# Splat attention: a query strip of its own for the first map, and score products over 32 rows

## The diff under test

The first map reads a second query strip, `plain_strip`, instead of the common one. ScalarE fills it from the same PSUM bank right behind the common strip, with a scale of one number per partition: 1 on the 16 rows of a head, 0 on the 16 rows of features. The first map's products now contract over all 32 rows of a strip, 16 of which are zero on the side of the queries. VectorE makes the column of ones and zeros once with the other constants.

```diff
+            plain_strip = sb("plain_strip", [P, 3, T])
+            plain_rows = sb("plain_rows", [P, 1])
...
-            def strip_rows(j, m):
-
-                return slice(STRIP * j, STRIP * j + (DH1 if kind == "splat" and not m else STRIP))
+            def queries_of(m, s):
+
+                return plain_strip[:, s % 3, :] if kind == "splat" and not m else strip["q"][:, s % strip["q"].shape[1], :]
...
-                rows = strip_rows(j, m)
+                rows = slice(STRIP * j, STRIP * (j + 1))
...
-                queries = strip["q"][:, s % strip["q"].shape[1], :]
+                queries = queries_of(m, s)
...
-                    queries = strip["q"][:, s % 3, :]
+                    queries = queries_of(m, s)
                 keys = strip["k2" if m and kind == "differential" else "k"][:, s % 3, :]
-                rows = strip_rows(j, m)
...
                     last = nc.scalar.copy(target[:, s % target.shape[1], :], bank)
+                    if kind == "splat" and what == "q strip":
+                        if s == 0:
+                            after(act, minus_made, 2)
+                        last = nc.scalar.activation(plain_strip[:, s % 3, :], bank, ACT.Copy, scale=plain_rows[:, 0:1])
...
                 link(nc.vector.tensor_reduce(picked[:, :, :], here, axis=AX.X, op=ALU.max))
+                link(nc.vector.tensor_reduce(plain_rows[:, :], picked[:, 0, :], axis=AX.X, op=ALU.max))
```

## The computation

```python
std_out = out_proj(softmax(where(mask, scores, neg)))
gauss = exp(-0.5 * sum(diff * diff, -1) / scales ** 2)
dirp = tanh(einsum('bhsnd,hnd->bhsn', diff, dirn))
splat_attn = einsum('bhin,bhjn->bhij', amp_b * qg, kg) + directional_strength * einsum('bhin,bhjn->bhij', amp_b * qg * qd, kg * kd)
gsa_scores = scores + position_sensitivity * splat_attn
gsa_out = out_proj(softmax(where(mask, gsa_scores, neg)))
return (1.0 - blend) * std_out + blend * gsa_out
```

## The kernel as it stood

| what | before |
|---|---|
| time, median of 3 runs | 3735.81 us (3734.43 to 3746.81) |
| the profiled execution's own time | 3743.37 us |
| its span | 3741.7 us |
| mean granted TensorE clock | 0.935 |
| TensorE busy | 3553.9 us (95%) |
| VectorE busy | 1748.4 us (47%) |
| ScalarE busy | 1090.5 us (29%) |

### Its profile

One profiled execution on the slowest core, in us unless ns is written; L12 is line 12 of the kernel. 1 busy time (PEld: TensorE's weight loads), 2 busy tenths in 40 slices (PEclk: granted clock), 3 DMA queues, 4 the chain that ended last, 5 costly groups with the idle time before them and its releaser, 6 DMA issues. The chain is left out here.

```text
span 3741.7 us, 59202 instructions
## 1 busy us (share of the span) xinstructions
PE 3553.9 (95%) x23550; PEld 2146.0 (57%) x23550; DVE 1748.4 (47%) x5751; ACT 1090.5 (29%) x2235; POOL 258.4 (7%) x311
## 2 busy tenths in 40 slices
PE   8999999997999998799999988999989998899998
PEld 5666666664656565466566654444446665444444
DVE  4454544444556462555454523333336554333333
ACT  2333333331345353144444431000003443100000
POOL 0000000001021121011010010000000000000000
PEclk9999999997899997789897879999998998999999
DMA  2111111110000000000000010122210001112221
GB/s 70 44 43 46 45 44 44 46 44 18 1 2 2 2 2 1 23 1 2 1 2 1 2 55 11 32 45 32 33 21 1 2 2 55 11 32 45 32 33 31
DMA packets 32865, 89.64 MB, mean 24 GB/s; under 512 B 6005, under 2 KB 9717, under 8 KB 30329
## 3 DMA queue, kind: packets, MB, share of 16 engines
q1 hardware_dynamic: 29160, 76.38, 8.8%
q0 software_dynamic: 3472, 9.97, 0.9%
HBM read 67.33 MB, written 2.10 MB: 19 GB/s over the span
## 5 line engine op out<-in xcount | busy, mean ns | idle before, releaser
L2117 DVE CUSTOM_DVE_ANT_0 splat_added<-bank,strip_mask 128x384 f32<-128x384 f32 (+3 forms) x512 | 231.3, 488 | 237.9 <-PE bank L1771 236.4
L2117 DVE CUSTOM_DVE_ANT_0 differential_added<-bank,strip_mask 128x384 f32<-128x384 f32 (+3 forms) x512 | 231.9, 487 | 154.6 <-PE bank L1771 148.3
L1771 PE MATMUL bank<-splat_k_strip,splat_q_strip 32*128 32x128 f32 (+7 forms) x1024 | 296.4, 522 | 6.6 <-DVE splat_tops L2117 6.6
L1800 PE MATMUL bank<-splat_q_strip,splat_k_strip 16*128 16x512 f32 (+7 forms) x1024 | 293.4, 492 | 0.0
L1771 PE MATMUL bank<-differential_k_strip,differential_q_strip 32*128 32x512 f32 (+3 forms) x1024 | 268.0, 492 | 11.5 <-DVE differential_q_rows L2117 10.7
L1800 PE MATMUL bank<-differential_top_strip,differential_k_strip 32*128 32x512 f32 (+3 forms) x1024 | 272.8, 481 | 0.0
L587 DVE COPY big_pT<-bank 128x128 f32<-128x128 f32 (+3 forms) x256 | 125.5, 490 | 311.3 <-PE bank L420 310.2
L1876 ACT ACTIVATE splat_pT<-bank 128x512 f32<-128x512 f32 (+1 forms) x384 | 189.6, 524 | 250.1 <-PE bank L1800 247.9
L1789 PE MATMUL bank<-strip_eye,strip_future 32*128 32x32 bf16 x5120 | 255.6, 175 | 0.8 <-ACT differential_pT L1876 0.2
L2641 ACT ACTIVATE moe_silu<-bank 128x512 f32<-128x512 f32 x64 | 38.2, 597 | 739.0 <-PE bank L2536 739.0
L397 PE MATMUL bank<-x_normed_T,big_w 128*128 128x512 f32 x512 | 246.1, 604 | 0.7 <-ACT x_normed_T L241 0.7
(11 more groups left out here) (379 smaller groups left out, 6499.9 us busy)
## 6 DMA issues: line engine op xcount, KB each, us to landing
big_w<-in_big_w SPq DMA_DIRECT2D x64, 449.0 KB, 3.2
moe_w<-in_moe_w SPq DMA_DIRECT2D x16, 1248.0 KB, 5.4
moe_rep<-moe_softT SPq DMA_DIRECT2D x128, 128.0 KB
big_wo<-in_big_wo POOLq DMA_DIRECT2D x64, 128.0 KB, 2.3
moe_sw<-in_moe_shared SPq DMA_DIRECT2D x2, 1088.0 KB, 5.2
out<-x_resid SPq DMA_DIRECT2D x1, 2048.0 KB, 7.5
x_resid<-in_x POOLq DMA_DIRECT2D x1, 1536.0 KB, 8.2
x_resid<-in_x SPq DMA_DIRECT2D x1, 512.0 KB, 3.9
```

Of the source, the lines that this page charges most:

```text
L1771: last = nc.tensor.matmul(bank[:, at:at + (i + 1) * P], queries[rows, i * P:(i + 1) * P], keys[rows, 0:(i + 1) * P], start=True, stop=True)
L1800: last = nc.tensor.matmul(bank[:, at:at + T - i * P], keys[rows, i * P:(i + 1) * P], queries[rows, i * P:T], start=False, stop=True, skip_ ...
L2117: last = nc.vector.tensor_tensor_reduce(scratch, bank[:, at:at + width], mask[:, T - width:T], 1.0, -3e38, ALU.add, ALU.max, top)
```

## Measured

The kernel now needs 1.4% less time.

| | before | after |
|---|---|---|
| time, median | 3741.31 us (4 runs, 3734.43 to 3755.43) | 3692.14 us (4 runs, 3686.51 to 3692.32) |
| ratio to before | | 0.986 (95% interval 0.9827 to 0.9893) |
| span of the profiled execution | 3741.7 us | 3690.6 us |
| mean granted clock | 0.935 | 0.949 |
| TensorE busy | 3553.9 us | 3503.2 us |

The change made the kernel 1.4% faster by the ratio; the medians differ by 49 us and the two profiled spans by 51.1 us.

The account below looks back on a forecast made before the run. TensorE was taken to bound the splat stage, its time being work divided by clock; 23 us back from a higher clock, copies charged nothing, start operations below 1 us, gave 3713 us from 3736, range 3680 to 3738 us.

Parts of the forecast that it names:

- The splat stage is bound by TensorE, so its time is work divided by clock: Splat stage: TensorE busy 578.19 of 584.00 us, no other engine near, so time is its work divided by its clock.
- At one clock, 16 rows take as long as 32: TensorE products: at full clock 0.58 us for 512 columns over 16 or 32 rows, so only the clock can move.
- Falls of the clock come behind 16-row score products: Splat stage: in four falls followed, clock drops from 2.4 to 1.2 GHz right behind 16-row score products.
- The clock rises from 0.86 to that of the differential stage, about 0.90, and 23 us come back: Splat stage: lower-level time goes from 164 us to some 112 us, 52 us less; 45% is loss, so 23 us return.
- the stretch of 584 us: Splat stage: the length the sum used, with 28% of it, 164 us, at the lower clock level.
- The copies cost nothing on the path: ScalarE: added copies take 0.586 us for each of 16 strips, 9.4 us in all; delay covered, nothing charged.
- The other side, in which the rows have no part and the time is 3745 us: Splat stage: falls stay, copies delay a path without slack, about 3745 us; chance 0.26 was given for within 0.3%.
- the 9 us that were to be added: Whole kernel, if rows have no part: copies delay exponentials and strips, 3736 + 9 = 3745 us.

## Review

### Why the prediction was right, and where its size fell short

**The main cause of the measured outcome is TensorE's granted clock, and the clock goes by the number of rows that the score products contract over.** With nothing changed but the rows of the first map, from 16 to 32 in the kernel before (its first map then gets the splat term too), the time was 3690.33 us, 0.9841 of before; with the added strip and copies alone, at 16 rows, it was 0.9997 of before. With 8 rows it rose to 1.0205 of before. The clock of the splat stage was 0.73, 0.85 and 0.95 at 8, 16 and 32 rows, and the stage took 706.5, 623.6 and 568 us with the same number of products. A change of rows alters a product and the load of its weights together (16x128 against 32x128); no run separates the two.

- *The splat stage is bound by TensorE, so its time is work divided by clock.* Right. TensorE is busy 617.01 of 623.60 us before and 561.48 of 568.10 us after, and the stage's 55.5 us account for the 51.1 us between the spans (3.6 us went to a later start).
- *At one clock, 16 rows take as long as 32.* Right: 0.58 us and 0.59 us for 512 columns, and 8 rows took 0.59 us too. The Trainium skill, in "TensorE: Matmul & The Clock Gate", part 2 on what happens when a matmul is issued, says that the throughput goes by the columns that are streamed; the trace agrees, by these numbers. By that rule alone the change would have been worth nothing.
- *Falls of the clock come behind 16-row score products.* Right, and now tried: in the stage's inner part seven of nine falls stood behind such stretches, and with 32 rows those seven are gone; the two that are left, in both kernels, come at pauses of 0.78 us. But in the stretch of 1795 to 1801 us that the prediction names, only the first pass (the scores for the maxima) made 16-row products; the shifted pass (the same scores again, for the exponentials) made the second map's, over 32 rows. So it wasn't seen beforehand that the first pass decides: that pass alone at 32 rows gave 3692.26 us, all of the gain, and the shifted pass alone 3726.11 us, about half of it.
- *The clock rises from 0.86 to that of the differential stage, about 0.90, and 23 us come back.* This is the step that was mis-sized: 49 us came back, because the splat stage went to 0.95, above the stage that it was to be like. The differential stage's mean of 0.90 isn't what 32-row score products give in a running stage; it is low because of that stage's ends, above all its first 82 us. The kernel before, from the differential stage's first score product to the end of its last shifted one, then its start, its inner part and the stretch with its end, and last the inner part of the splat stage:

```profile
918.00:1468.90 550.90, 538.78 (x5792) 339.62 (x5792) 295.63 (x1248) 248.39 (x494) 92.35 (x96) 0.90 0.01 2
918.00:1000.00 82.00, 79.38 (x524) 49.03 (x524) 45.80 (x197) 20.35 (x39) 2.01 (x2) 0.75 0.01 1
1000.00:1400.00 400.00, 391.13 (x4545) 250.97 (x4544) 228.82 (x963) 195.43 (x389) 78.51 (x82) 0.96 0.01 2
1400.00:1480.00 80.00, 71.26 (x765) 41.16 (x760) 22.35 (x94) 33.47 (x68) 17.30 (x19) 0.79 0.00 1
1640.00:2090.00 450.00, 446.14 (x4683) 280.99 (x4678) 234.53 (x971) 196.99 (x378) 50.74 (x57) 0.87 0.01 2
```

  And the start and the inner part of the splat stage of the kernel after:

```profile
1572.50:1640.00 67.50, 65.75 (x471) 42.47 (x472) 40.27 (x165) 20.56 (x36) 10.39 (x5) 0.87 0.00 1
1640.00:2080.00 440.00, 435.46 (x5109) 285.18 (x5105) 254.82 (x1060) 221.72 (x426) 51.56 (x58) 0.98 0.01 2
```

  These rows give length, busy time of TensorE, its weight loads, VectorE, ScalarE and GpSimd, and then the granted clock. The inner parts are alike once all score products have 32 rows, 0.96 and 0.98; the starts are not, 0.75 against 0.87, and why the clock stays low longer at the start of the differential stage isn't shown. With the measured 0.95, the stage's time at the lower level goes from 30% of 623.6 us to 10% of 568.1 us, 130 us less; at a loss of 45% (a product of 0.58 us takes 1.06 us there) that is 59 us, near the 55.5 us measured. A smaller part of the miss is the stretch of 584 us that the sum went by, which leaves out the end of the stage: over all 623.6 us, 0.90 would have made it an estimated 31 us, by the same sum.
- *The copies cost nothing on the path.* Right. With the copies and without the rows the ratio was 0.9997 (0.9973 to 1.0022). One took 0.693 us and not 0.586 us, off the path.
- *The other side, in which the rows have no part and the time is 3745 us.* It didn't come about, because the rows do have the part. The copies alone measured 3746.23 us, but that is near 3745 us by chance: the kernel before took 3749.23 us beside it, and the 9 us that were to be added didn't show (ratio 0.9997).

### What to carry to other kernels

Where TensorE is the bound and its clock falls within a stage, look at what ran right before the falls; products that contract over few rows are a candidate, although each is as long as a taller one. Adding rows of zeros took no time on TensorE at a given clock and was worth 1.4% of the kernel here; taking rows away, from 16 to 8, cost 2%. When a clock is borrowed from another stage for a forecast, look first at where in that stage it is low: here its start and end held its mean at 0.90, and its inner part, at 0.96, was the better guide.

### What the runs showed of the hardware that was not expected

- The clock fell from 2.4 to 1.2 GHz behind stretches with 16-row score products in which TensorE was busy nearly all the time: 5.67 of 6 us before the fall at 1802 us, and with 5.68 of 6 us in the same place and 32 rows it did not fall. The Trainium skill, in "TensorE: Matmul & The Clock Gate", part 1 on the clock gate, says that the gate is set by how busy the engine has been, and names idle time as what lowers it. The trace agrees where TensorE paused (a fall followed 2.32 busy of 3 us, with all score products at 32 rows), but not here: the busy time was alike and the rows differed.
- Rows that are zero on the side of the queries, with data on the side of the keys, hold the clock as rows of data on both sides do: 0.95 in the stage for both, 3692.14 us and 3690.33 us.
- The effect comes by degrees: the stage's clock was 0.73 at 8 rows and 0.85 at 16, and with 24 rows the time ranged from 3694.34 to 3722.12 us from one execution to the next, against 3686.51 to 3697.51 us at 32.
- The two passes of scores don't add up: all of the gain with 32 rows in the first pass alone (3692.26 us), about half with the shifted pass alone (3726.11 us). What sets the difference stays open.
